# Attention over 8192 tokens: the pass that finds row maxima moves from blocks of 512 queries to halves of 256

## The diff under test

The pass over the maxima works in halves of 256 queries. The pieces of half h are spread over the pairs between the shift of half h-1 and the fourth pair ahead of half h; there is a shift, and a write of the shift row, for each half (32 in place of 16). In a half whose diagonal tiles are 128 and 256 keys wide, both tiles share one piece, with two reductions. A block's queries are loaded by seven DMAs in place of four, and later: the load of block T+2 is issued when half 1 of block T opens. Halves 0 and 1 are both done before the first scores.

```diff
-    PIECES = NH // HEADS * SUB
-    first_piece = [PIECES * (T * (T + 1) // 2) for T in range(NB + 1)]
-    pieces_at, turned_at = {}, {0: -1}
-    for T in range(1, NB):
-        start, end = first_pair[T - 1], first_pair[T] - (3 if T > 2 else 2)
-        pieces = first_piece[T + 1] - first_piece[T]
+    HALVES = 2 * NB
+    first_of = [0] * HALVES
+    for q, half in opens_half.items():
+        first_of[half] = q
+    pieces = []
+    for half in range(HALVES):
+        T, H = divmod(half, 2)
+        subtiles = (2 * H, 2 * H + 1)
+        for unit in range(T + 1):
+            for group in ([subtiles] if unit == 0 and H == 0 else [(s,) for s in subtiles]):
+                for pair in range(NH // HEADS):
+                    pieces.append((half, unit, group, pair))
+    pieces_of = [[m for m, piece in enumerate(pieces) if piece[0] == half] for half in range(HALVES)]
+    reads = [0]
+    for half, unit, group, pair in pieces:
+        reads.append(reads[-1] + len(group))
+    pieces_at = {}
+    turned_at = [-1, -1, 1, 3] + [first - 4 for first in first_of[4:]]
+    for half in range(2, HALVES):
+        start, end, total = max(turned_at[half - 1], 0), turned_at[half], len(pieces_of[half])
         for q in range(start, end):
-            here = range((q - start) * pieces // (end - start), (q + 1 - start) * pieces // (end - start))
-            pieces_at[q, 0] = [(T, n) for n in here[:AT_ONCE]]
-            pieces_at[q, 1] = [(T, n) for n in here[AT_ONCE:]]
-        turned_at[T] = end
+            here = pieces_of[half][(q - start) * total // (end - start):(q + 1 - start) * total // (end - start)]
+            pieces_at[q, 0], pieces_at[q, 1] = here[:AT_ONCE], here[AT_ONCE:]
...
             def load_queries(T):
-                cols = ds(T * BT, BT)
-                sp.dma_start(q_heads[:, T % 2], dram["q_hi"][:, cols]).then_inc(queries_loaded, 16)
+                sp.dma_start(q_heads[:, T % 2], dram["q_hi"][:, T * BT:(T + 1) * BT]).then_inc(queries_loaded, 16)
                 for part, name in enumerate(("q_hi", "q_hi", "q_lo")):
-                    sp.dma_start(q_stack[part * HD:(part + 1) * HD, T % QBUF],
-                                 dram[name][:, cols].rearrange("(h d) t -> d h t", d=HD)).then_inc(queries_loaded, 16)
-
-            def place_shift(T):
-                sp.wait_ge(ring_read, ring_at["shift", T] + 1)
-                sp.dma_start(q_stack[SHIFT_ROW:STACK, T % QBUF, :, :].rearrange("p h (s t) -> p (h s) t", s=SUB),
+                    for H in range(2):
+                        cols = ds(T * BT + H * HALF, HALF)
+                        sp.dma_start(q_stack[part * HD:(part + 1) * HD, T % QBUF, H],
+                                     dram[name][:, cols].rearrange("(h d) t -> d h t", d=HD)).then_inc(queries_loaded, 16)
+
+            def place_shift(half):
+                T, H = divmod(half, 2)
+                sp.wait_ge(ring_read, ring_at["shift", half] + 1)
+                sp.dma_start(q_stack[SHIFT_ROW:STACK, T % QBUF, H, :, :].rearrange("p h (s t) -> p (h s) t", t=P),
                              max_rows[:]).then_inc(shift_placed, 16)
...
+            sp.wait_ge(queries_loaded, LOADS)
+            load_queries(1)
             place_shift(0)
-            for T in range(1, QBUF):
-                sp.wait_ge(queries_loaded, 64 * T)
-                load_queries(T)
+            place_shift(1)
             for q in range(PAIRS):
                 T = pairs[q][0]
-                if q == first_pair[T] and 1 <= T and T + 2 < NB:
-                    sp.wait_ge(pair_used, first_pair[T])
-                    sp.wait_ge(queries_loaded, 64 * (T + 2))
+                if q == first_of[2 * T + 1] and T + 2 < NB:
+                    sp.wait_ge(pair_used, q)
+                    sp.wait_ge(queries_loaded, LOADS * (T + 2))
                     load_queries(T + 2)
...
-                if T + 1 < NB and q == turned_at[T + 1]:
-                    place_shift(T + 1)
-            sp.wait_ge(shift_placed, 16 * NB)
-            sp.wait_ge(queries_loaded, 64 * NB)
+                for half in range(2, HALVES):
+                    if q == turned_at[half]:
+                        place_shift(half)
...
-            def reduce_piece(T, n):
-                m = first_piece[T] + n
-                unit, rest = divmod(n, PIECES)
-                s, heads = divmod(rest, NH // HEADS)
-                width = (s + 1) * P if unit == 0 else BT
-                base = m % MAX_BUFFERS * HEADS
+            def reduce_piece(m):
+                half, unit, group, pair = pieces[m]
+                heads, base = slice(pair * HEADS, (pair + 1) * HEADS), m % MAX_BUFFERS * HEADS
                 dve.wait_ge(max_filled, m + 1)
-                nc.vector.tensor_reduce(unit_max[:, heads * HEADS:(heads + 1) * HEADS, s, unit],
-                                        ps_max[:, base:base + HEADS, 0:width], AX_X, ALU.max).then_inc(max_read, 1)
-
-            def find_shift(T):
-                dve.wait_ge(max_read, first_piece[T + 1])
-                if T:
-                    dve.wait_ge(ring_filled, ring_at["shift", T - 1] + 1)
-                nc.vector.tensor_reduce(minus_max[:], unit_max[:, :, :, 0:T + 1].rearrange("p h s u -> p (h s) u"),
+                if m == pieces_of[half][0] and half >= 2:
+                    dve.wait_ge(negated, half - 1)
+                at = 0
+                for s in group:
+                    width = (s + 1) * P if unit == 0 else BT
+                    nc.vector.tensor_reduce(unit_max[:, half % 2, heads, s % 2, unit], ps_max[:, base:base + HEADS, at:at + width],
+                                            AX_X, ALU.max).then_inc(max_read, 1)
+                    at += width
+
+            def find_shift(half):
+                dve.wait_ge(max_read, reads[pieces_of[half][-1] + 1])
+                if half:
+                    dve.wait_ge(ring_filled, ring_at["shift", half - 1] + 1)
+                units = half // 2 + 1
+                nc.vector.tensor_reduce(minus_max[:], unit_max[:, half % 2, :, :, 0:units].rearrange("p h s u -> p (h s) u"),
                                         AX_X, ALU.max, negate=True).then_inc(negated, 1)
...
-            def max_piece(T, n):
-                m = first_piece[T] + n
-                unit, rest = divmod(n, PIECES)
-                s, heads = divmod(rest, NH // HEADS)
-                G, diagonal = units_of(T)[unit], unit == 0
-                width = (s + 1) * P if diagonal else BT
-                base = m % MAX_BUFFERS * HEADS
+            def max_piece(m):
+                half, unit, group, pair = pieces[m]
+                T = half // 2
+                G, diagonal, base = units_of(T)[unit], unit == 0, m % MAX_BUFFERS * HEADS
+                if m == pieces_of[half][0]:
+                    pe.wait_ge(queries_loaded, LOADS * (T + 1))
+                    if half == 4:
+                        pe.wait_ge(keys_rest, 16)
                 if m >= MAX_BUFFERS:
-                    pe.wait_ge(max_read, m - MAX_BUFFERS + 1)
-                for at in range(HEADS):
-                    rows = slice((heads * HEADS + at) * HD, (heads * HEADS + at + 1) * HD)
-                    last = nc.tensor.matmul(ps_max[:, base + at, 0:width], q_heads[rows, T % 2, s * P:(s + 1) * P],
-                                            k_heads[rows, G * BT:G * BT + width], start=True, stop=not diagonal)
-                if diagonal:
-                    for at in range(HEADS):
-                        last = nc.tensor.matmul(ps_max[:, base + at, width - P:width], keep["ident16"][:],
-                                                keep["mask_ts"][:], start=False, stop=True)
+                    pe.wait_ge(max_read, reads[m - MAX_BUFFERS + 1])
+                at = 0
+                for s in group:
+                    width = (s + 1) * P if diagonal else BT
+                    for n in range(HEADS):
+                        rows = slice((pair * HEADS + n) * HD, (pair * HEADS + n + 1) * HD)
+                        last = nc.tensor.matmul(ps_max[:, base + n, at:at + width], q_heads[rows, T % 2, s * P:(s + 1) * P],
+                                                k_heads[rows, G * BT:G * BT + width], start=True, stop=not diagonal)
+                    at += width
+                    if diagonal:
+                        for n in range(HEADS):
+                            last = nc.tensor.matmul(ps_max[:, base + n, at - P:at], keep["ident16"][:], keep["mask_ts"][:],
+                                                    start=False, stop=True)
                 last.then_inc(max_filled, 1)
 
-            def turn_max(T):
+            def turn_max(half):
                 out = next_bank()
-                pe.wait_ge(negated, T + 1)
-                nc.tensor.transpose(out[0:TILES, 0:P], minus_max[:], keep["ident"][:]).then_inc(ring_filled, 1)
+                pe.wait_ge(negated, half + 1)
```

(105 more changed lines are left out.)

## The computation

```python
def reference(x, adj, ...):                     # x: 8192 x 128
    x = x + _L0_gnn_ref(_layernorm(x), adj, W)   # graph stage
    h = _rmsnorm(_layernorm(x), ln1_w)           # 4 query heads, 2 key heads, 32 wide
    q, k, v = rope(h @ wq.T), rope(h @ wk.T), h @ wv.T
    scores = einsum('bhtd,bhsd->bhts', q, k) / sqrt(32)
    scores = where(causal, scores, -1e30)
    att = softmax(scores, axis=-1)
    x = x + (att @ v) @ wo.T
    ...                                          # router, 8 experts, top 2
```

## Baseline

| what | value |
|---|---|
| time, median of 3 runs | 3833.33 us (3832.91 to 3833.93) |
| the profiled execution: its own time, its span | 3826.77 us, 3825.0 us |
| TensorE / VectorE / ScalarE / GpSimd busy | 3173.0 / 2575.3 / 1429.0 / 1691.0 us |
| L1182, VectorE reduces a piece | 1088 times, 1170 ns each |
| L961, GpSimd adds a pair | 480 times, 2356 ns each |
| L1055, ScalarE exponentials | 2112 times, 595 ns each |
| L1422, score matmuls | 2112, 385 ns each |
| L1404, maximum-pass matmuls | 2176, 380 ns each |
| L1415, turn of the maxima (TensorE) | 16, median 277 ns |
| fills of `scratch_slots` (DMA, 2080 KB each) | 16, 14.3 us to landing |

### One profiled run, no edit

One profiled execution on the slowest core, in us unless ns is written; L12 is line 12 of the kernel. 1 busy time (PEld: TensorE's weight loads), 2 busy tenths in 40 slices (PEclk: granted clock), 3 DMA queues, 4 the chain that ended last, 5 costly groups with the idle time before them and its releaser, 6 DMA issues. The chain is left out here.

```text
span 3825.0 us, 56560 instructions
## 1 busy us (share of the span) xinstructions
PE 3173.0 (83%) x22353; PEld 1375.2 (36%) x22353; DVE 2575.3 (67%) x2736; ACT 1429.0 (37%) x2827; POOL 1691.0 (44%) x1094
## 2 busy tenths in 40 slices
PE   2578889899678776899999999999999999847990
PEld 1334444444233332333333333333333333324650
DVE  8888877573334445677877887787978793316773
ACT  0000000000000002555666666666666666745660
POOL 0000000002111122555777578767688868853654
PEclk9778999999888886999999999999999999978995
DMA  9898867586566642522221000000000000012226
GB/s 374 351 388 355 328 284 306 231 335 226 188 249 243 244 146 90 185 101 76 90 87 63 12 9 22 17 1 13 1 20 11 12 2 22 4 51 58 76 65 224
DMA packets 163324, 531.92 MB, mean 139 GB/s; under 512 B 19953, under 2 KB 59642, under 8 KB 118150
## 3 DMA queue, kind: packets, MB, share of 16 engines
q1 hardware_dynamic: 116840, 473.35, 32.2%
q10 hardware_dynamic: 33024, 31.47, 2.5%
q0 software_dynamic: 13200, 23.50, 1.9%
HBM read 434.70 MB, written 92.15 MB: 138 GB/s over the span
## 5 line engine op out<-in xcount | busy, mean ns | idle before, releaser
L1182 DVE TENSOR_REDUCE unit_max<-ps_max 128x2 f32<-128x1024 f32 (+1 forms) x1088 | 1223.7, 1170 | 375.4 <-PE ps_max L1408 193.1
L961 POOL TENSOR_TENSOR chunk_sum<-chunk_sum,probs 128x1024 f32<-128x1024 f32 x480 | 1130.8, 2356 | 419.6 <-ACT probs L1055 410.1
L1055 ACT ACTIVATE probs<-ps_ring 128x512 f32<-128x512 f32 x2112 | 1098.7, 595 | 564.5 <-PE ps_ring L1422 521.8
L537 PE MATMUL ps_gather<-ring,keep_attended 128*128 128x512 f32 x1688 | 802.7, 633 | 141.0 <-DMA ring<-in_adj 117.6
L1422 PE MATMUL ps_ring<-q_stack,keep_shared 97*128 97x512 f16 x2112 | 665.5, 385 | 48.3 <-ACT probs L1055 40.1
L1437 PE MATMUL ps_acc<-probs,keep_shared 128*32 128x256 f32 (+1 forms) x8448 | 568.7, 387 | 0.0
L537 PEld LDWEIGHTS ps_gather<-ring,keep_attended 128*128 128x128 f32 x1688 | 337.7, 205 | 551.1 <-issue 551.1
L352 DVE TENSOR_TENSOR work<-work,ring 128x2048 f32<-128x2048 f32 x195 | 446.6, 2290 | 34.9 <-DMA ring<-in_adj 31.2
L1404 PE MATMUL ps_max<-k_heads,q_heads 32*128 32x512 f16 (+3 forms) x2176 | 338.2, 380 | 131.9 <-DVE unit_max L1182 103.0
L322 POOL DMA_DIRECT2D scratch_lower<-lower x13 | 7.3, 559 | 807.6 <-ACT lower L460 807.6
L1446 PE MATMUL ps_acc<-probs,keep_ones_heads 128*32 128x256 f32 (+1 forms) x4224 | 328.9, 380 | 0.0
(11 more groups left out here) (239 smaller groups left out, 2726.2 us busy)
## 6 DMA issues: line engine op xcount, KB each, us to landing
ring<-in_adj SPq DMA_DIRECT2D x302, 1024.0 KB, 13.8
keep_shared<-in_adj SPq DMA_DIRECT2D x45, 1024.0 KB, 11.1
scratch_slots<-empty_rows SPq DMA_DIRECT2D x16, 2080.0 KB, 14.3
scratch_parts<-empty_part SPq DMA_DIRECT2D x8, 2048.0 KB, 13.9
moe_parts<-scratch_parts SPq DMA_DIRECT2D x64, 256.0 KB, 4.7
moe_x_rows<-scratch_slots SPq DMA_DIRECT2D x39, 260.0 KB, 2.7
x_in<-in_x SPq DMA_DIRECT2D x16, 256.0 KB, 13.3
x_in<-in_x ACTq DMA_DIRECT2D x16, 256.0 KB, 4.1
```

The source lines that it names most:

```text
L537: last = nc.tensor.matmul(bank[:], support[:, s * SUB + c, :], tile_of[g, is_again][:, c * BT:(c + 1) * BT], start=(first and c == 0), sto ...
L961: steps.then(nc.gpsimd.tensor_tensor(totals, totals, weights, ALU.add))
L1055: nc.scalar.activation(probs[:, q % SLOTS, i, kv, :, lo:], halves(bank)[:, :, lo:], ACT.Exp, scale=SCALE).then_inc(ring_read, 1)
L1182: nc.vector.tensor_reduce(unit_max[:, heads * HEADS:(heads + 1) * HEADS, s, unit], ps_max[:, base:base + HEADS, 0:width], AX_X, ALU.max).t ...
```

## Measured

Run time went down by 3.6%.

The changed kernel takes 3693.86 us (median of 4 runs, 3692.46 to 3697.04) against 3833.63 us before: ratio 0.9636, 95% interval 0.9621 to 0.9652. The profiled execution took 3697.04 us, with a span of 3695.3 us.

A forecast was written before the change was run, and what follows sets the result against it. TensorE's order of work was taken to set the pace. A 186 us gain less losses of 8, 15, 3 and 25 us left about 135 us: 3833 - 135 = 3698 us, range 3668 to 3750.

The forecast's parts named there:

- main step: Pairs of the attention loop: two pieces are free, only the third costs; 172 third pieces fall away, worth 186 us.
- a third piece costs 1.08 us: Attention-loop pairs: 0.32 us standing alone, the rest in the pair behind, whose second piece waits for VectorE to empty a buffer.
- The gross gain of 186 us: Maximum-pass pieces: third pieces go from about 236 to about 64, so 172 fall away at 1.08 us each.
- The shift rows behind the fills, 15 us: Halves 3, 5 and 7: shift rows issued behind two to four fills of 14.3 us each, a loss of 15 us.
- GpSimd's part of the 25 us: Pairs of 2.9 us: GpSimd's 2.36 us a pair with scatters, together with VectorE's routing bursts, loses 25 us.
- 8 us for 16 more shifts: Shifts between halves: 16 more at an estimated 0.5 us each, a loss of 8 us.
- 3 us for the start: Start of the pass: two shifts in a row, a loss of 3 us.
- the pairs of block 15 could be filled for nothing: Block 15: pieces move into its pairs that were empty, which costs nothing.
- 51 of losses: Whole kernel: shifts 8 us, shift rows behind fills 15, start 3, GpSimd and VectorE 25, all set against the 186 us gain.

## Looking back

### Why the prediction was right, and where steps missed

The prediction was 3698 us; 3693.86 was measured. In its main step it was right; the nearness of the sum is in part luck, as misses cancel.

**The main cause: 170 maximum-pass pieces no longer stand third in their pair.** A piece is two score matmuls of the pass that finds row maxima and their reduction by VectorE; a pair is one turn of the attention loop, with two pieces between its score tiles and any third one behind its weighting. Queries go in 16 blocks of two halves. The prediction had read that a pair takes 2.91 us with no pieces or with two, and that a third piece costs 1.08 us, 0.32 for itself and the rest in the pair behind it. The traces bear this out: plain pairs take 2.92 us with none or two in either kernel, and 4.01 with a third. Two pieces are free, since TensorE makes them as four matmuls side by side in the time of two (0.39 us), where in a pair without pieces it waits for ScalarE. In the kernel before:

```profile
3332.11 0.39 PE L1422 MATMUL ps_ring<-q_stack,keep_shared 97*128 97x512 f16 x1 [0.34 <-ACT probs L1055]
```

A third piece breaks the rhythm: its reduction (1.17 us) still runs when the next pair's second piece wants the buffer, so that pair waits 0.47 us and makes its two pieces one after the other, 0.32 us more. With the crowding alone put back (120 more third pieces, everything else as changed) the kernel took 3785.77 us, 92 more. With VectorE's reductions cut to a quarter of the columns the kernel before took 3654.54 us in its one run, 176 less (at most 21 of it by a higher granted clock), and a third piece cost only its own 0.32 us: plain pairs with one fell from 4.01 to 3.24 us.

**The wait is less than half of its price.** From the first clearing to the last (the matmul that clears the accumulator as a half opens) the changed kernel is 133 us shorter. The recorded waits of TensorE for VectorE fell by 55 us only, from 102.7 to 47.6. Who reads the gain off them forecasts about 3780 us. The other part is no wait for VectorE in the profile: TensorE's busy time fell by 58 us with the same matmuls, and its waits for ScalarE fell from 29.4 to 10.7 us.

**The gross gain of 186 us was too high.** The counts were near (236 and 66; the prediction had 236 and 64), but not every third piece costs the full price: 32 of before were followed by a pair without pieces and cost 0.32 us (plain pairs of this kind took 3.24 us). For the 18 of them outside the first pair of all, where 14 extra pieces stood in a row, that takes some 14 us off, and leaves about 170 us.

**The shift rows behind the fills, 15 us, did not happen.** A half's first scores wait for its shift row, a small DMA that holds its row maxima. The prediction let that DMA stand behind the 2 MB fills of `scratch_slots` that are issued in the same block. The sync engine's own instructions in the changed kernel show another order:

```profile
1510.24 0.70 SPq L901 DMA_DIRECT2D q_stack<-max_rows  x1
1511.33 4.91 SPq L912 DMA_DIRECT2D scratch_slots<-empty_rows  x3
...
1529.00 0.72 SPq L901 DMA_DIRECT2D q_stack<-max_rows  x1
```

It issues the fills of block 2 as soon as it has placed the shift that was next (1510.24), since nothing makes it wait for their pair. The three fills took 7.9, 14.2 and 19.0 us to land, so two were down and the last had 2.8 us left when the next shift went out at 1529.00. No first scores waited for it: TensorE waited for shift rows 2.1 us in the whole stretch, and 2.0 before.

**GpSimd's part of the 25 us did not happen, VectorE's did, and more.** The prediction took 25 us off for GpSimd, with a scatter (a DMA that it issues for the expert stage) every second pair, and for VectorE, with routing beside the reductions. In the changed kernel, pairs with a scatter and nothing else keep the pace, as this stretch shows; GpSimd falls behind and catches up inside its four buffers:

```profile
2249.68 0.60 PE L1450 MATMUL ps_ring<-q_stack,keep_shared 97*128 97x512 f16 x2
...
2251.62 0.99 POOL L1016 DMA_INDIRECT scratch_slots<-batch_rows,keep_slot_index  x1 [0.28 <-POOL chunk_sum L978]
...
2252.59 0.61 PE L1450 MATMUL ps_ring<-q_stack,keep_shared 97*128 97x512 f16 x2
2252.64 4.80 POOL L978 TENSOR_TENSOR chunk_sum<-chunk_sum,probs 128x1024 f32<-128x1024 f32 x2
...
2255.51 0.60 PE L1450 MATMUL ps_ring<-q_stack,keep_shared 97*128 97x512 f16 x2
```

(2249.68 to 2252.59 and on to 2255.51: 2.91 and 2.92 us.) VectorE is what takes time back. Beside routing (VectorE's choice of experts), pairs with two pieces took 3.50 us in the mean in the changed kernel, 84 of them, and 3.11 with the reductions cut to a quarter of their width. In pairs with routing and nothing else the mean had been 3.27 us before and was 3.44 after, and there were 70 in place of 43. Between first and last clearing the two full kernels differ by 133 us, where the third pieces alone ask for 170; the two with cut reductions differ by 42, where 170 x 0.32 = 54 is asked. So of some 37 us given back about 25 hang on VectorE, and about 12 do not. This is a difference of differences, with one run of each cut kernel, and so a rough figure.

**The small terms were near.** The prediction had 8 us for 16 more shifts: pairs with a shift and no other extra (but a scatter in some) lie 0.46 us over the plain price, 7 us in all. That holds the pieces of the diagonal that stand in some of them; before, in pairs without pieces, a shift cost 0.11 us (3.02). The prediction had 3 us for the start, with its two shifts in a row, and they did not happen: from the first matmul of the maximum pass to the first clearing of the accumulator the changed kernel took 16.4 us and the kernel before 16.6. Its first clearing stands 3.1 us later because that first matmul does (1450.35 against 1447.10), behind a graph stage that is the same in both. With the crowding alone put back it stood at 1444.19, so this is the spread of single executions. That the pairs of block 15 could be filled for nothing was a little too good: the first half of that block went from 95.8 to 100.3 us, of which two third pieces are 2.2.

**Not forecast: the clock.** In the stretch of all halves TensorE was granted its lower level (1.2 GHz) for 64 us before and 38 us after. Most of the difference lies in the first blocks: up to 1545 us the mean granted clock was 0.78 before and 0.89 after. There TensorE of before had stood idle more (15.2 us busy of the 20 from 1500 to 1520, after 19.5). At half speed a stretch gives back at most half its length, so this is worth at most 13 us of the gain.

So the sum came out near because misses cancel. The prediction had 186 us of gain and 51 of losses; the runs show about 170 and 37. The 16 us too much of gain stand against 15 us of a DMA wait that was none and 3 us at the start that were none, while the loss to VectorE was put down too small and in part to GpSimd.

### What to carry to other kernels

When side work, such as these pieces, is slotted into a steady loop, count how many pieces fall into each turn, and price the turns by kind (none, two, three) from start to start in the timeline: a schedule that puts exactly what fits under the existing wait into every turn can be worth far more than the waits it removes (133 us against 55 here), since small matmuls that start together overlap and those that a wait has parted do not. Before you fear a queue, look at what makes its engine wait between the two issues. And when a loop is tightened, look next at the engine whose load per turn has not fallen: here VectorE.

### What the hardware showed beyond that

Four 32-row matmuls of 512 columns, for four heads that sit in four different groups of 32 rows, take 0.39 us in one group, and two of them take 0.39 as well. The Trainium skill, "TensorEngine Tiling (Array Packing)", section Key Properties, says that tiles operate independently and can run matmuls in parallel; the traces agree, and add that two pieces parted by a wait take 0.32 us more of TensorE than two in one group.

Small VectorE operations of routing with two inputs in SBUF take 0.29 us or up to some 2 us in the same kernel, and which it is hangs on GpSimd. From the timeline of the kernel before with the cut reductions:

```profile
2603.46 0.29 DVE L1243 TENSOR_TENSOR chance<-logits,total 128x128 f32<-128x128 f32 x1
2603.52 2.45 POOL L961 TENSOR_TENSOR chunk_sum<-chunk_sum,probs 128x1024 f32<-128x1024 f32 x1 [2.24 <-ACT probs L1055]
...
2609.68 2.47 POOL L961 TENSOR_TENSOR chunk_sum<-chunk_sum,probs 128x1024 f32<-128x1024 f32 x1 [0.88 <-ACT probs L1055]
...
2609.97 0.29 DVE L1254 TENSOR_REDUCE top<-scored 128x16 f32<-128x128 f32 x1
2610.29 2.01 DVE L1255 TENSOR_TENSOR first<-scored,top 128x128 f32<-128x128 f32 x1
...
2612.59 2.36 POOL L961 TENSOR_TENSOR chunk_sum<-chunk_sum,probs 128x1024 f32<-128x1024 f32 x1 [0.44 <-ACT probs L1055]
...
2613.00 2.10 DVE L1259 SCALAR_TENSOR_TENSOR chance<-first,chance 128x128 f32<-128x128 f32 x1
...
2615.45 0.29 DVE L1248 TENSOR_TENSOR scored<-chance,best 128x128 f32<-128x128 f32 x1
```

L1243 starts just ahead of an addition of GpSimd (2603.46 against 2603.52) and takes 0.29 us. L1255 starts inside one and takes 2.01, to 2612.30, where the addition ends at 2612.15. L1259 does the same inside the next (to 2615.10; that ends at 2614.95). L1254, a reduction with one input, takes 0.29 inside an addition, and L1248, ahead of the next addition at 2615.50, takes 0.29 with two inputs. The Trainium skill, "GPSIMD Engine Reference", section 8, says that GpSimd shares its SBUF interfaces with VectorE and contends with instructions that have two SBUF inputs; the trace agrees. In the changed kernel 21 of 45 such operations of 128x128 start inside an addition, and every one ends 0.15 us behind it; they take 0.84 us in the mean, some 12 us of VectorE in all. So it can explain a part of how routing holds up the reductions of the maximum pass, and of what was given back; that is argued and not tested, as no kernel with the additions elsewhere was run.
